# Attention with experts: layouts ahead of the experts on ScalarE, the attention sum on VectorE, early work spread wider

### What does this kernel compute?

```python
xn = _layernorm(x)                                   # x: (4, 512, 128)
# attention: 16 heads of rank 64
xq = jnp.einsum('btd,hrd->bthr', xn, Q)
xk = jnp.einsum('bud,hrd->buhr', xn, K)
attn = softmax(jnp.einsum('bthr,buhr->bthu', xq, xk) / sqrt(dim), axis=3)
a = jnp.einsum('bthu,bud,hde->bte', attn, xn, VO)
# experts: top-1 gate, 8 experts, capacity 320, DFF 512, on all 2048 tokens
combine, dispatch = _top1_gate(tokens, wg, capacity)
dispatched = jnp.einsum('sec,sm->ecm', dispatch, tokens)
h = jax.nn.relu(jnp.einsum('ecm,emf->ecf', dispatched, w1) + b1[:, None, :])
expert_out = jnp.einsum('ecf,efm->ecm', h, w2) + b2[:, None, :]
f = jnp.einsum('sec,ecm->sm', combine, expert_out)
out = x + a + f
```

### Which lines change?

Six things are moved; what is computed stays the same. ScalarE's DMA queue issues the layouts of the last step ahead of the experts (nine DMAs), in two portions among the experts' first copies; SyncE no longer does. The high part of the first w1 is made in the step (4, 1), that is step 17, and its low part in (4, 2), instead of (4, 3) and "experts"; the load of the second w1 moves to SyncE's "experts", the first rows' load from (4, 1) to (4, 2). VectorE adds each y into acc between its two low parts of a step; GpSimd only waits for y there in the written-out steps. The VO quarters 2 and 3 are loaded at (1, 0) and (1, 3), not (0, 1) and (0, 2). The clears, the selection and the scatter are each about a step later, as are the low tokens. add_rows waits until the batch's attention sums are complete.

```diff
@@ -308,14 +308,16 @@
 
         TOKENS_IN = {(1, 1): 1, (1, 2): 2, (1, 3): 3}
         TOKENS_BEHIND = {(1, 2): 1, (1, 3): 2, (2, 0): 3}
-        LOGITS_IN = {(1, 0): 0, (1, 2): 1, (1, 3): 2, (2, 0): 3}
-        PLACES_IN = (2, 2)
+        LOGITS_IN = {(1, 1): 0, (1, 2): 1, (1, 3): 2, (2, 0): 3}
+        PLACES_IN = (2, 3)
 
         def laid_out(eng, quad, k, *sems):
 
             for s in (Step(quad, k + 2 - k % 2), Step(quad, k + 3 - k % 2)):
                 for laid, by in sems:
                     eng.wait_ge(laid[s.slot], s.laid() * by)
+
+        halves = [slice(0, R), slice(R, P)]
 
         block = ctx.enter_context(nc.Block())
 
@@ -346,9 +348,6 @@
                 sp.dma_start(w_cur[s.par][:, :, :].rearrange("d s e -> d (s e)").bitcast(fp32),
                              w[:, bass.ds(s.h, 1), :].rearrange("d o f -> d (o f)").bitcast(fp32))\
                   .then_inc(w_in[s.par], 16)
-
-            halves = [slice(0, R), slice(R, P)]
-
 
             def lay_out_queries(s, half, made):
                 for to in halves:
@@ -446,16 +445,16 @@
                     load_w2(0, 0)
                 elif part == (3, 0):
                     load_w2(1, 1)
-                elif part == (EXPERTS_AT - 1, 1):
+                elif part == (EXPERTS_AT - 1, 2):
                     sp.wait_ge(scattered, 16 * TILES)
                     for q in range(2):
                         load_rows(q, q)
+                elif part == "experts":
+
                     load_w1(1)
-                elif part == "experts":
-
                     expert_io(0, 0, behind=False)
                     expert_io(1, 1)
-                    one(EXPERTS_AT - 1, 3, None)
+                    load_w(Step(EXPERTS_AT - 1, 9))
                     with sp.Fori(1, E // 2 - 1) as i:
                         for q in range(2):
                             expert_io(i * 2 + q, q)
@@ -464,7 +463,7 @@
                     store_rows(E - 1, 1)
                 elif part == (QUADS - 1, 3):
                     for b in range(B):
-                        sp.wait_ge(rows_added, b + 1)
+                        sp.wait_ge(rows_added, (1, 3, 4, 4)[b])
                         if b < B - 1:
                             sp.wait_ge(acc_ok, (b + 1) * H)
                             sp.dma_start(out_v[:, b, :, :], acc[:, b, :, :]).then_inc(stored, 16)
@@ -582,21 +581,22 @@
                                             in_offset=bass.IndirectOffsetOnAxis(ap=idx_out[:, t:t + 1], axis=0)).then_inc(gathered[t // NT], 16)
 
             def add_rows(b):
-
                 rows_b = xn[:, b * NT:b * NT + NT, :]
                 pool.wait_ge(gathered[b], 16 * NT)
                 link(pool.tensor_tensor(rows_b, rows_b, gate[:, b * NT:b * NT + NT].unsqueeze(2).to_broadcast([P, NT, D]), ALU.mult))
+                if b < B - 1:
+                    pool.wait_ge(acc_ok, (b + 1) * H)
                 pool.tensor_tensor(acc[:, b, :, :], acc[:, b, :, :], rows_b, ALU.add).then_inc(rows_added, 1)
-                pool.wait_ge(rows_added, b + 1)
 
             def one(quad, k, batch):
+
                 s2 = Step(quad, k - 2)
-                if s2.real() and not (isinstance(s2.n, int) and s2.n >= HEADS - 2):
-                    b = s2.b if isinstance(s2.n, int) else batch
+                if isinstance(s2.n, int) and 0 <= s2.n < HEADS - 2:
                     pool.wait_ge(y_ok, s2.n * 2 + 2)
-                    if s2.at_least(1):
-                        pool.wait_ge(acc_ok, s2.n)
-                    pool.tensor_tensor(acc[:, b, :, :], acc[:, b, :, :], y_sb[s2.par][:, :, :], ALU.add).then_inc(acc_ok, 1)
+
+            def low_weights(e, q):
+                pool.wait_ge(w1_hi_ok, e + 1)
+                pool.tensor_tensor(w1_lo[q], w1_cur[:, :], w1_hi[q].bitcast(fp32), ALU.subtract).then_inc(w1_ok, 1)
 
             for part in steps(pool, one):
                 if part == (0, 0):
@@ -604,28 +604,27 @@
                     load_vo(1)
                 elif part == (0, 1):
                     take_first(1)
-                    load_vo(2)
-                elif part == (0, 2):
-                    take_first(2)
-                    load_vo(3)
                 elif part == (0, 3):
                     inverse_root(1, NT, TILES)
-                    take_first(3)
                 elif part == (1, 0):
                     pool.wait_ge(scale_ok, 1)
                     normalise(1)
+                    load_vo(2)
                 elif part == (1, 1):
                     normalise(2)
                 elif part == (1, 2):
                     normalise(3)
                 elif part == (1, 3):
+                    take_first(2)
+                    load_vo(3)
+                elif part == (2, 0):
                     clear_rows(0)
                     clear_rows(1)
-                elif part == (2, 0):
+                elif part == (2, 1):
+                    take_first(3)
                     clear_rows(2)
                     clear_rows(3)
-                    low_tokens(1)
-                elif part == (2, 1):
+                elif part == (2, 2):
 
                     pool.wait_ge(onehot_ok, 1)
                     for i, back in enumerate((1, 2, 4, 8)):
@@ -640,7 +639,7 @@
                     fold(r1[:, 5, :], r3[:, 2, :, :])
                     pool.wait_ge(gate_exp_ok, 1)
                     fold(r1[:, 2, :], r3[:, 1, :, :], gate_sum_ok)
-                elif part == (2, 2):
+                elif part == (2, 3):
                     pool.wait_ge(place_read, 1)
                     pool.wait_ge(gate_sum_ok, 2)
                     link(pool.tensor_tensor(r3[:, 0, :, :], logits[:, :, :], onehot[:, :, :], ALU.mult))
@@ -657,27 +656,29 @@
                     link(pool.tensor_tensor(r1[:, 0, :], r1[:, 0, :], r1[:, 6, :], ALU.mult))
                     link(pool.tensor_tensor(r1[:, 0, :], r1[:, 0, :], spare[:, :], ALU.add))
                     pool.tensor_copy(idx_in[:, :], r1[:, 0, :]).then_inc(idx_ok, 1)
-                elif part == (2, 3):
+                elif part == (3, 0):
                     pool.wait_ge(zero_ok, 64)
                     pool.wait_ge(idx_ok, 3)
                     scatter(0, 3)
-                elif part == (3, 0):
+                elif part == (3, 1):
                     scatter(3, 6)
-                elif part == (3, 1):
-                    scatter(6, 9)
                 elif part == (3, 2):
-                    scatter(9, 12)
+                    scatter(6, 10)
                 elif part == (3, 3):
-                    scatter(12, 16)
+                    scatter(10, 13)
+                    low_tokens(1)
                 elif part == (4, 0):
+                    scatter(13, 16)
+                elif part == (4, 1):
                     low_tokens(2)
-                elif part == (4, 1):
+                elif part == (4, 2):
+                    low_weights(0, 0)
                     low_tokens(3)
                 elif part == "experts":
-                    with pool.Fori(0, E // 2) as i:
+                    low_weights(1, 1)
+                    with pool.Fori(1, E // 2) as i:
                         for q in range(2):
-                            pool.wait_ge(w1_hi_ok, i * 2 + q + 1)
-                            pool.tensor_tensor(w1_lo[q], w1_cur[:, :], w1_hi[q].bitcast(fp32), ALU.subtract).then_inc(w1_ok, 1)
+                            low_weights(i * 2 + q, q)
                 elif part == (EXPERTS_AT, 0):
                     for q in range(2):
                         pool.wait_ge(eo_out[q], 32 * (E // 2))
@@ -694,11 +695,11 @@
                 elif part == (8, 1):
                     add_rows(0)
                 elif part == (8, 2):
+                    add_rows(3)
+                elif part == (8, 3):
                     add_rows(1)
-                elif part == (8, 3):
+                elif part == (QUADS - 1, 0):
                     add_rows(2)
-                elif part == (12, 0):
-                    add_rows(3)
 
 
         @block.scalar
@@ -838,11 +839,18 @@
                     laid_out(act, quad, k, *([(k_hl_in, 32), (k_1h_in, 16)] if k % 2 else [(q_hh_in, 32)]))
                     project_high(a4)
 
+            def lay_out_last(parts):
+
+                for operand, upper_lower, half, signal in parts:
+                    for to, made in zip(halves, upper_lower):
+                        if made is not None:
+                            act.dma_start(operand[to, :].bitcast(fp32), made[halves[half], :].bitcast(fp32)).then_inc(signal, 16)
+
             for part in steps(act, one):
                 if part == (2, 1):
                     act.wait_ge(gate_in_ok, 1)
                     act.activation(r3[:, 1, :, :], r3[:, 0, :, :], ACT.Exp).then_inc(gate_exp_ok, 1)
-                elif part == (EXPERTS_AT - 1, 3):
+                elif part == (EXPERTS_AT - 1, 1):
                     weights_high(0, 0)
                 elif part == "experts":
 
@@ -854,11 +862,24 @@
                     rows_high(0, 0)
```

(25 more changed lines are left out.)

### Where does the old version spend its time?

The page is one execution under the profiler, slowest core; times in us unless marked ns, Lnnn a source line. Parts: engine busy times, 40 slices in busy tenths (PEclk is TensorE's granted clock), DMA queues, the critical chain, the costliest instruction groups (busy, mean ns, idle before and its releaser), DMA issues.

```text
span 560.6 us, 10173 instructions
## 1 busy us (share of the span) xinstructions
PE 531.0 (95%) x2765; PEld 436.9 (78%) x2765; DVE 452.8 (81%) x780; ACT 410.8 (73%) x734; POOL 242.3 (43%) x206
## 2 busy tenths in 40 slices
PE   4797999999999869999999999999999999999997
PEld 3475788788887758888888888888888888888876
DVE  5988988988888425588888888888888888888884
ACT  4675887888886112288888888888888888888884
POOL 6234775687853211077222277422222522222221
PEclk9999999999999979999999999999999999999999
DMA  5887546667552555145554555555555455555510
GB/s 151 154 129 157 133 114 181 158 174 194 147 130 81 152 151 151 55 129 150 130 121 122 129 151 133 131 128 122 122 125 121 122 124 125 132 132 131 135 55 19
DMA packets 58038, 72.87 MB, mean 130 GB/s; under 512 B 8752, under 2 KB 31568, under 8 KB 58000
## 3 DMA queue, kind: packets, MB, share of 16 engines
q1 hardware_dynamic: 55952, 66.90, 47.5%
q0 software_dynamic: 2048, 5.51, 5.7%
HBM read 11.29 MB, written 4.72 MB: 29 GB/s over the span
## 4 chain that ended last, share of the span: by engine, by line
PE 82%; issue 5%; DVE 4%; DMA 3%; SPq 3%; ACT 1%; POOL 1%; DVEq 0%; POOLq 0%; ACTq 0%
PE M L1196 10%; PE OUT L1308 10%; PE OUT L1309 10%; PE OUT L1310 10%; PE OUT L1344 10%; PE SC L1276 10%; PE SC L1277 9%; PE OUT L1235 3%; PE OUT L1236 2%; PE OUT L1237 2%; PE M L1427 2%; PE OUT L1427 2%; DMA k_1h<-hi_made 2%; PE M L1224 1%; DVE negmax L943 1%
## 5 line engine op out<-in xcount | busy, mean ns | idle before, releaser
L599 POOL TENSOR_TENSOR acc<-acc,y_sb 128x512 f32<-128x512 f32 x62 | 123.6, 1993 | 236.3 <-ACT y_sb L796 230.3
L943 DVE TENSOR_REDUCE negmax<-M 128x1 fp32r<-128x512 f32 x256 | 169.9, 685 | 32.0 <-PE M L1196 28.7
L1056 DVE TENSOR_TENSOR p_lo<-probs,p_hi 128x1024 fp32r<-128x1024 f32 x128 | 168.3, 1315 | 24.9 <-ACT p_hi L808 24.9
L803 ACT ACTIVATE probs<-SC 128x1024 f32<-128x1024 f32 x128 | 133.0, 1039 | 65.4 <-PE SC L1277 65.3
L808 ACT ACTIVATE p_hi<-SC 128x1024 fp32r<-128x1024 f32 x128 | 133.7, 1044 | 0.0
L1196 PE MATMUL M<-k_hl,q_hh 128*128 128x512 f32 x256 | 97.0, 418 | 5.7 <-issue 2.9
L1276 PE MATMUL SC<-q_hh,k_hl 128*128 128x512 f32 x256 | 100.9, 394 | 0.9 <-DVE W L913 0.6
L1308 PE MATMUL OUT<-p_hi,xa 128*128 128x512 f32 x252 | 100.3, 398 | 0.0
L1277 PE MATMUL SC<-q_ml,k_1h 128*128 128x512 f32 x256 | 100.1, 391 | 0.0
L1310 PE MATMUL OUT<-p_lo,xa 128*128 128x512 f32 x252 | 99.7, 396 | 0.0
L1309 PE MATMUL OUT<-p_hi,xa 128*128 128x512 f32 x252 | 99.7, 396 | 0.0
(11 more groups left out here) (191 smaller groups left out, 588.8 us busy)
## 6 DMA issues: line engine op xcount, KB each, us to landing
q_hh<-hi_made SPq DMA_DIRECT2D x124, 128.0 KB, 2.4
q_ml<-lo_made SPq DMA_DIRECT2D x62, 128.0 KB, 2.4
k_hl<-hi_made SPq DMA_DIRECT2D x62, 128.0 KB, 2.4
k_hl<-lo_made SPq DMA_DIRECT2D x62, 128.0 KB, 2.4
k_1h<-hi_made SPq DMA_DIRECT2D x62, 128.0 KB, 2.4
w_cur<-W SPq DMA_DIRECT2D x58, 128.0 KB, 2.1
w_cur<-in_L_ffn_w SPq DMA_DIRECT2D x16, 256.0 KB, 3.0
expert_rows_in<-eo POOLq DMA_DIRECT2D x4, 320.0 KB, 3.8
```

What stands on the lines that cost most here:

```text
L599: pool.tensor_tensor(acc[:, b, :, :], acc[:, b, :, :], y_sb[s2.par][:, :, :], ALU.add).then_inc(acc_ok, 1)
L803: act.activation(probs[half][:, :], SC[half][:, :], ACT.Exp, scale=SCALE)
L943: dve.tensor_reduce(negmax[s.par][:, j % 2, j // 2 * 32:j // 2 * 32 + 1], M[j % 2][:, :], AX.X, ALU.max, negate=True).then_inc(max_ok, 1)
L1056: dve.tensor_tensor(lo, probs[half][:, :], hi.bitcast(fp32), ALU.subtract).then_inc(p_lo_ok, 1)
```

### How long did it take before?

| | before |
|---|---|
| median of 3 runs | 562.03 us |
| the profiled execution, its own time | 562.46 us |
| its span | 560.6 us |
| PE busy | 531.0 us (95%) |
| DVE busy | 452.8 us (81%) |
| ACT busy | 410.8 us (73%) |
| POOL busy | 242.3 us (43%) |
| granted clock, mean | 0.992 |

### What happened to the run time?

New time over old: 0.9935, so faster.

The changed kernel takes 558.93 us (median of 6 runs, 557.84 to 560.16); the kernel before, beside it, 562.08 us. The ratio is 0.9935, with a 95% interval of 0.9913 to 0.9956: faster by 0.65%, where 553 us had been forecast. The profiled execution took 560.16 us, its span is 557.7 us, against 562.46 and 560.6 before.

A forecast was written before the change was run, and what follows sets the result against it. TensorE was taken to set the time through most of the run; 7.3 + 2.1 - 1 + 1.5 - 1 = 8.9 us won, so 553 us, with a range of 547 to 560.

The forecast's parts named there:

- The step that failed: Steady part: each sum moved to VectorE takes about 0.66 us, fits the free 1.0 us a step, so nothing is counted.
- The experts: Among the experts: two TensorE waits gone, 7.3 us, and 2.1 us of clock back, less 1 us for w1's buffer.
- 4.9 us of waiting for rows: Among the experts: TensorE's wait for a later expert's rows, queued behind layouts on SyncE, counted as gone, 4.9 us.
- 2.4 us ahead of a first product: Among the experts: TensorE's wait ahead of a first product, counted as gone, 2.4 us.
- 2.1 us of clock: Behind the experts' long wait: full clock returns some 1.6 us, and perhaps 0.5 us of the stretch before.
- 1 us for the single w1 buffer: Among the experts: w1 has one buffer and may set the pace itself, so 1 us is taken off.
- The early steps: Early on: VO's loads leaving the crowded start win perhaps 1.5 us; VectorE's sums may cost 1 us.
- 1.5 us from VO's later loads: Early on: VO's loads leave the crowded start, where TensorE waits 2.9 us ahead of a maxima product; perhaps 1.5 us won.
- 1 us lost to the sum: Early on: VectorE's sums begin in the same stretch and may cost 1 us.
- The way to the other side that had been named: All 62 steps: the sum lengthens VectorE's chain past TensorE's step by 0.2 us, 12 us, ending at 565 us; slower 0.07.

### Why was the prediction wrong?

The forecast was 553 us with a range of 547 to 560; measured were 558.93 us, a gain of 3.15 us where 8.9 had been summed. The sign was right, and about a third of the gain came. The main cause is one term that had been set to zero: the sum of y into acc, moved from GpSimd to VectorE, made instructions of the two engines hold each other up in seven steps, for 7.1 us. In the profiled executions the start was 1.15 us longer, for which nothing had been forecast, and the experts gave 0.65 us less, while the early steps gave 2.8 us more and the end 0.2: together the 6 us between the 8.9 forecast and the 2.9 us by which the span fell.

**The step that failed: behind the early steps, the sum on VectorE was counted as free.** The forecast took VectorE's free 1.0 us in a step of 7.33 us, set a sum of 0.66 us against it and counted nothing. The size was right (0.67 us when undisturbed, 0.735 us in the mean), and in steps 21 to 33 and 37 to 60, in which GpSimd has no arithmetic of its own left, the length stays 7.33 us. But the slack was taken from steady steps alone and applied to all of them. In the steps where GpSimd still has two-input instructions (the gathered rows late in the kernel, low parts ahead of the experts), it used to do its own sum first. With the sum gone they start as soon as y is there, just before VectorE begins its sum and its second low part, which both read two operands from SBUF. In the late steps those then take 1.07 and 2.31 us instead of 0.67 and 1.21. This costs 3.80 us in steps 34 to 36, 1.43 us at steps 61 and 62 and 1.90 us at steps 18 and 19, 7.1 us in all. That is the main cause of the shortfall, and it is shown. With GpSimd's late additions held back until that low part was done, and nothing else altered, steps 34 to 36 came back to 7.33 us and step 61 from 7.97 to 6.63, and the kernel took 553.99 us. With GpSimd's low parts just ahead of the experts held back too, step 19 came back from 8.83 to 7.34 us, and the kernel took 551.85 us. With the sum put back on GpSimd, steps 18 and 19 took 14.62 us with the same low parts where the change puts them, and the kernel 550.82 us. The sum moved alone made the kernel before slower, 572.75 us against 564.55. The moved sum thus costs about 8 us either way it is measured, 1.6 to 1.9 us of it in the early steps, and even with both kinds of GpSimd's work held back it brought nothing: in the steady steps, where TensorE sets 7.33 us, taking the sum off GpSimd bought no time.

The Trainium skill, in SBUF — State Buffer, section "Who interferes with whom", says that a VectorE instruction with two SBUF inputs contends with a GpSimd instruction that reads SBUF, that what they share is an exclusive lock, and that the order of issue decides which one blocks. The traces agree to about 0.1 us: a low part of 1.21 us that starts at 326.83 us, while GpSimd is at work until 328.06, ends at 329.15, and one that started before GpSimd did keeps 1.22 us. One pair is too close for the profile's starts to tell the order: a sum recorded 0.13 us ahead of a GpSimd subtraction (95.73 and 95.86 us, with the sum moved alone) was the one that waited, 2.36 us long. The same section says that with at most one SBUF input, outside its 2-port modes, VectorE does not contend with GpSimd; beside its instructions on PSUM, GpSimd's two ran at 1.04 and 1.28 us and VectorE's at 0.69 and 1.28 us for two.

**The experts: right in the mechanism and the total, with luck in the parts.** Counted were 4.9 us of waiting for rows and 2.4 us ahead of a first product, 2.1 us of clock, less 1 us for the single w1 buffer, 8.4 us. The experts' part alone shortened that stretch from 62.31 to 53.88 us, by 8.4 us; in the whole change it was 7.75. The granted clock, 0.60 in the stretch with the long wait and 0.73 behind it before, stayed at 1.00. The wait for rows did not go away whole, as had been counted: 1.5 us are left in the whole change, 1.1 with the experts' part alone. Against that the 1 us set aside for the single w1 buffer hardly came, as TensorE's waits for a w1's low part are 0.7 us where they were 0.5. These two misses nearly cancel.

**The early steps: both signs right, both sizes too small.** The forecast was 1.5 us from VO's later loads and 1 us lost to the sum. With VO's third and fourth quarter alone put back to the early steps, steps 0 to 12 took 3.4 us more. With the sum back on GpSimd they took 1.9 us less. Net they were 3.26 us shorter than before, where 0.5 had been forecast; if the parts add, some 1.8 us of that are of the other moves (clears, selection, scatter, low tokens), which no run takes apart. Step 3 shows the part of VO: 11.48 us before, 7.46 changed, 11.70 with VO early. The windows from 33 to 52 us, of the kernel before, the changed one and the one with VO early, have the DMA share as the last number but one and the granted clock ahead of it:

```profile
33.00:52.00 19.00, 15.93 (x78) 12.30 (x78) 14.42 (x28) 12.62 (x23) 8.93 (x8) 1.00 0.91 160
```
```profile
33.00:52.00 19.00, 18.43 (x89) 14.41 (x88) 16.86 (x47) 13.75 (x26) 1.48 (x2) 1.00 0.59 140
```
```profile
33.00:52.00 19.00, 16.09 (x70) 12.39 (x70) 13.35 (x30) 10.77 (x22) 5.33 (x6) 0.91 0.91 167
```

With VO early the DMA engines are busy for 0.91 of the time and TensorE for 16 of 19 us; without it, 0.59 and 18.4 us. The layouts take longer to land in the crowd, and TensorE's wait ahead of a maxima product, 2.9 us before, is 0.3 us in the changed kernel and 2.6 with VO early. From 20 to 52 us, again before, changed and with VO early (the last number is the median from issue to landing, in us):

```profile
k_1h<-hi_made SPq DMA_DIRECT2D x4, 128.0 KB, 7.2
```
```profile
k_1h<-hi_made SPq DMA_DIRECT2D x4, 128.0 KB, 2.4
```
```profile
k_1h<-hi_made SPq DMA_DIRECT2D x4, 128.0 KB, 7.6
```

With VO early the granted clock is 0.91 in that window besides, so a part of the 3.4 us is clock; how much was not separated.

**The start: not foreseen, and open.** The first mark comes 1.15 us later than before. The last section has what is known of it.

**The way to the other side that had been named** was VectorE's chain growing past TensorE's step by 0.2 us in all 62 steps. That does not happen: the loss behind the early steps sits in seven steps, at 0.1 to 1.5 us each.

### What carries over to other kernels?

Slack read from steady steps holds for those alone: before work moves to an engine, look at the steps where the other engine still has work, and ask what will now start earlier there. Put GpSimd's arithmetic where VectorE reads PSUM, by a wait on VectorE's last two-input instruction; here that one wait in four places was worth 5 us. In this kernel GpSimd was off the critical path and taking its work away won nothing, so ask first what an engine's idle time costs. Test the parts of a change one by one: with the experts' part alone the kernel took 555.78 us, with the whole change 558.93.

### What did the runs show of the hardware?

GpSimd's own sum had been touching VectorE in every steady step before the change: the second low part took 1.38 us there, and 1.21 once that sum was gone, within 0.4 us of idle time that hid it. That is most of why the changed kernel's VectorE is only 0.4 us a step busier for a sum of 0.67.

The later start shows in TensorE's first 512-column products. Before they start 0.34 us apart at first and 0.23 from 11.32 us on:

```profile
10.98 0.49 PE L1172 MATMUL SC<-xp,p_lo 128*128 128x512 f32 x1
11.32 0.40 PE L1173 MATMUL SC<-xp,p_lo 128*128 128x512 f32 x1
11.55 0.39 PE L1175 MATMUL SC<-xp,p_lo 128*128 128x512 f32 x1
```

In the changed kernel they are 0.43 us apart:

```profile
10.67 0.63 PE L1204 MATMUL SC<-xp,p_lo 128*128 128x512 f32 x1
11.10 0.63 PE L1201 MATMUL SC<-xp,p_lo 128*128 128x512 f32 x1
11.53 0.63 PE L1202 MATMUL SC<-xp,p_lo 128*128 128x512 f32 x1
```

512 columns in 0.43 us are the 1.2 GHz level (512 / 0.43 us = 1.19 GHz), although the granted clock of this stretch is given as 1.00 in both. TensorE's work ahead of them is the same: eight transposes of weights and four of tokens. The first mark came late (17.5 to 18.0 us) in every profile but those of the kernel before and of the experts' part alone (16.60 and 16.66), also in the kernel with nothing but the sum moved, whose instructions up to there are those of the kernel before. Each kernel had one profile, so whether it belongs to the kernel or to the execution stays open; it is worth 1.2 us, and no experiment was made on it.
